# Second attention: softmax sums, their inverse and the output projection in another form

**Profiler page.** One profiled execution on the slowest core, in us unless ns is written; L12 is line 12 of the kernel. 1 busy time (PEld: TensorE's weight loads), 2 busy tenths in 40 slices (PEclk: granted clock), 3 DMA queues, 4 the chain that ended last, 5 costly groups with the idle time before them and its releaser, 6 DMA issues. The chain is left out here.

```text
span 3096.6 us, 49361 instructions
## 1 busy us (share of the span) xinstructions
PE 2754.1 (89%) x15616; PEld 1631.4 (53%) x15616; DVE 2261.9 (73%) x3851; ACT 1593.6 (51%) x2652; POOL 825.6 (27%) x735
## 2 busy tenths in 40 slices
PE   4888888887755799999999999999999987999998
PEld 2111111114533466566565665665665656888888
DVE  6999999996666788888888889888888752322222
ACT  2899999995311344444444444444444434444443
POOL 0000000003321544544544435445445320000000
PEclk7899999999887799999999999999999998999999
DMA  5311111100001000000000000000000001000000
GB/s 160 74 32 31 30 30 30 30 0 2 7 8 40 13 17 19 9 19 19 9 19 19 9 19 13 15 19 9 19 19 9 10 1 62 4 8 4 5 4 8
DMA packets 38906, 66.51 MB, mean 21 GB/s; under 512 B 4973, under 2 KB 23542, under 8 KB 38298
## 3 DMA queue, kind: packets, MB, share of 16 engines
q1 hardware_dynamic: 38810, 65.24, 7.5%
HBM read 37.70 MB, written 10.49 MB: 16 GB/s over the span
## 5 line engine op out<-in xcount | busy, mean ns | idle before, releaser
L357 DVE TENSOR_REDUCE s_neg_max<-s_scores 128x1 f32<-128x1024 f32 x512 | 597.5, 1214 | 35.4 <-PE s_scores L298 28.2
L382 ACT ACTIVATE s_exps<-s_scores,s_neg_max 128x1024 f32<-128x1024 f32 x512 | 569.7, 1115 | 58.2 <-DVE s_neg_max L357 54.3
L1274 DVE TENSOR_TENSOR s_exp_sum<-s_exp_sum,s_exps 128x512 f32<-128x512 f32 (+4 forms) x768 | 523.3, 724 | 19.0 <-PE s_outT L1084 14.8
L1173 ACT ACTIVATE s_exps<-s_scoresT 128x512 f32<-128x512 f32 (+3 forms) x640 | 287.1, 473 | 398.5 <-PE s_scoresT L1064 159.3
L298 PE MATMUL s_scores<-s_q_stack,s_k_stack 96*128 96x512 bf16 x1024 | 314.2, 393 | 86.3 <-ACT s_exps L382 49.8
L1232 DVE TENSOR_REDUCE s_max<-s_scores 128x1 f32<-128x132 f32 (+7 forms) x512 | 369.8, 750 | 25.9 <-PE s_scores L1038 20.2
L1063 PE MATMUL s_scoresT<-s_q,s_kHH 128*128 128x512 f32 (+3 forms) x768 | 339.8, 443 | 6.9 <-DMA s_q<-s_max_rows 1.7
L1520 ACT ACTIVATE s_hT<-s_ps_h,s_b 128x512 f32<-128x512 f32 x288 | 192.9, 691 | 225.1 <-PE s_ps_h L1453 224.3
L312 PE MATMUL s_post_acc<-s_exps,s_v_scaled 128*32 128x512 f32 x2048 | 275.9, 612 | 22.5 <-ACT post L372 21.8
L1607 DVE SCALAR_TENSOR_TENSOR s_acc<-s_ps_o,s_gates,s_acc 128x128 f32<-128x128 f32 x256 | 72.0, 344 | 304.1 <-PE s_ps_o L1466 304.1
L1084 PE MATMUL s_outT<-s_exps,s_v 128*64 128x512 f32 (+3 forms) x1280 | 293.6, 493 | 0.0
(11 more groups left out here) (198 smaller groups left out, 4684.0 us busy)
## 6 DMA issues: line engine op xcount, KB each, us to landing
s_h_batch<-hT SPq DMA_DIRECT2D x32, 512.0 KB, 3.3
s_q_stack<-q_parts SPq DMA_DIRECT2D x48, 192.0 KB
s_k_stack<-k_parts SPq DMA_DIRECT2D x48, 192.0 KB
s_w<-qkv_wT SPq DMA_DIRECT2D x32, 192.0 KB, 2.3
k_parts<-s_qk_parts SPq DMA_DIRECT2D x40, 128.0 KB, 2.4
q_parts<-s_qk_parts SPq DMA_DIRECT2D x24, 128.0 KB, 2.4
s_w<-w1T SPq DMA_DIRECT2D x1, 2304.0 KB, 9.0
s_w<-w2T SPq DMA_DIRECT2D x1, 2304.0 KB
```

Source lines behind the costliest of these rows:

```text
L357: nc.vector.tensor_reduce(nm[:, u % RING, h:h + 1], ps[n % RING][:], AX, ALU.max, negate=True).then_inc(max_ready, 1)
L382: nc.scalar.activation(e[:, u % RING, h, :], ps[n % RING][:], ACT.Exp, bias=nm[:, u % RING, h:h + 1], accum_out=den[:, u % RING, h:h + 1]) ...
L1173: nc.scalar.activation(out[:, 0:n_q], stp[r][:, 0:n_q], ACT.Exp, scale=SCALE).then_inc(st_free, 1)
L1274: nc.vector.tensor_tensor(esum[h][c][:, to], esum[h][c][:, to], e[h][RANK[m] % EB][:, of], ALU.add).then_inc(add_done, 1)
```

**Timings so far.**

| what | before |
|---|---|
| median of 3 runs | 3104.91 us (3101.33 to 3104.91) |
| profiled execution: time, span | 3098.44 us, 3096.6 us |
| the 31 bodies of the attention, 1090 to 2544 us | 1454 us |
| PE busy in them | 1408.87 us |
| DVE busy in them | 1208.43 us |
| ACT busy in them | 640.77 us |
| POOL busy in them | 642.46 us |

**Task.**

```python
k = jnp.concatenate([pm, k], axis=2)          # 4 persistent keys in front
v = jnp.concatenate([pm, v], axis=2)
scores = jnp.einsum('bhid,bhjd->bhij', q, k) * scale
scores = jnp.where(causal, scores, jnp.finfo(scores.dtype).min)
attn = jax.nn.softmax(scores, axis=-1)        # exp / sum over keys
out = jnp.einsum('bhij,bhjd->bhid', attn, v)
out = out.transpose(0, 2, 1, 3).reshape(b, n, heads * dim_head)
return out @ w_out.T
x = _layernorm(x + _L1_attn_ref(...), axis=-1)
```

**Modification.** The sum over the keys is taken with a block of 64 columns of ones as the stationary operand, each head on its own half of the array, so that every sum stands on the 64 rows of its head. It goes into the ring of the transposed scores. ACT takes one over it as exp(-ln(sum)); DVE multiplies `s_outT` by it on the way out of PSUM. One projection with the stacked weights of both heads then gives the result of both heads together, and DVE adds it to `x_tok` straight from PSUM; POOL's two additions go. The first half (`c` = 0) is handled at steps 7, 8 and 9 of the body, the second at steps 0, 1 and 3 of the next body.

```diff
+    SUMS_AT, NORM_AT, OUT_AT = (7, 0), (8, 1), (9, 3)
 # TensorE
-            def sums(n):
-                pe.wait_ge(add_done, (n + 1) * NA)
+            def sums(n, c):
+                pe.wait_ge(add_done, n * NA + LAST_ADD[c] + 1)
+                s, _ = st_use()
+                for h in range(2):
+                    last = nc.tensor.matmul(s[rows(h), 0:CH], ones[:], esum[h][c][:], start=True, stop=True, skip_group_check=True)
+                last.then_inc(st_full, 1)
+
+            def proj_out(n, c):
+                pe.wait_ge(oT_done, n * 2 + c + 1)
                 s = sa_use()
-                for h in range(2):
-                    for i in range(NI):
-                        last = nc.tensor.matmul(s[:, (h * NI + i) * ONES:(h * NI + i + 1) * ONES], esum[h][i // TC][:, i % TC * P:(i % TC + 1) * P],
-                                                ones[:], start=True, stop=True)
+                for t in range(TC):
+                    last = nc.tensor.matmul(s[:, t * D:(t + 1) * D], oT[c][:, t * P:(t + 1) * P],
+                                            wo[:, bass.ds(n % NP1, 1), :].rearrange("q o f -> q (o f)"), start=True, stop=True)
                 last.then_inc(sa_full, 1)
-
-            def proj_out(n):
-                pe.wait_ge(oT_done, n * 2 + 2)
-                for half in range(2):
-                    s = sa_use()
-                    for t in range(TC):
-                        i = half * TC + t
-                        last = nc.tensor.matmul(s[:, t * 2 * D:(t + 1) * 2 * D], oT[:, i * P:(i + 1) * P],
-                                                wo[:, bass.ds(n % NP1, 1), :, :].rearrange("q o h f -> q (o h f)"), start=True, stop=True)
-                    last.then_inc(sa_full, 1)
...
                             uses[m, h] = scores_t(before, 1 - p, h, m)
+                    if past is not None and m == SUMS_AT[1]:
+                        sums(past, 1)
...
+                    if past is not None and m == OUT_AT[1]:
+                        proj_out(past, 1)
+                    if before is not None and m == SUMS_AT[0]:
+                        sums(before, 0)
+                    if before is not None and m == OUT_AT[0]:
+                        proj_out(before, 0)
...
                     max_turn(n, 1)
-                if before is not None:
-                    sums(before)
-                    proj_out(before)
+                else:
+                    sums(before, 1)
+                    proj_out(before, 1)
 # ScalarE
-            def out_copy(n, c):
-                wait_if(act, x_done, n * 2)
-                act.wait_ge(pv_done, n * 2 * NB + (2 * TC if c == 0 else 2 * NB))
-                nc.scalar.activation(oT[:, c * CH:(c + 1) * CH], po[c][:], ACT.Copy).then_inc(oT_done, 1)
+            def reciprocals(n, c):
+
+                use, r = st.next()
+                act.wait_ge(st_full, use + 1)
+                wait_if(act, oT_done, n * 2 + c - 1)
+                nc.scalar.activation(rec[c][:], stp[r][:], ACT.Ln).then_inc(st_free, 1)
+                act.wait_ge(st_free, use + 1)
+                nc.scalar.activation(rec[c][:], rec[c][:], ACT.Exp, scale=-1.0).then_inc(rec_done, 1)
+
+            act.preload_act_table_set("natural_log_exp_and_others")
 # VectorE: instead of recip() and proj_out(n)
+            def normalise(n, c):
+                dve.wait_ge(rec_done, n * 2 + c + 1)
+                dve.wait_ge(pv_done, n * 2 * NB + (2 * TC if c == 0 else 2 * NB))
+                nc.vector.tensor_tensor(oT[c][:], po[c][:], rec[c][:], ALU.mult).then_inc(oT_done, 1)
+
+            def add_out(n, c):
+                s, _ = full()
+                x = x_tok[:, bass.ds(n // NP1 * NI + c * TC, TC), :]
+                nc.vector.tensor_tensor(x, x, s[:, 0:CH].rearrange("q (t f) -> q t f", f=D), ALU.add).then_inc(sa_free, 1)
 # GpSimd
-            def add_out(n, pairs_split):
-                pool.wait_ge(kl_done, pairs_split * 2)
-                for half in range(2):
-                    use, _ = sar.next()
-                    heads = o_tok[half]
-                    pool.wait_ge(sa_free, use + 1)
-                    nc.gpsimd.tensor_tensor(heads[:, :, 0, :], heads[:, :, 0, :], heads[:, :, 1, :], ALU.add).then_inc(heads_added, 1)
-                    pool.wait_ge(heads_added, n * 2 + half + 1)
-                    x = x_tok[:, bass.ds(n // NP1 * NI + half * TC, TC), :]
-                    nc.gpsimd.tensor_tensor(x, x, heads[:, :, 0, :], ALU.add).then_inc(x_done, 1)
```

More of the change, by code:

```diff
@@ L818, in attention1 @@
     NA = len(ADDS)
-    ONES = S // (2 * NI)
+    LAST_ADD = [max(a for (m, _, _), a in ADD_OF.items() if BLOCKS[m][0] == c) for c in range(2)]
     EB = 4
@@ L833, in attention1 @@
     QK_AT = {1: 0, 2: 1}
-    TURN_AT, COPY_AT = 10, 9
+    TURN_AT = 10
+    SUMS_AT, NORM_AT, OUT_AT = (7, 0), (8, 1), (9, 3)
     STACKS_AT = {-1: [(0, 0), (0, 1)], 0: [(0, 2)], 1: [(0, 3)], 2: [(1, 0)], 3: [(1, 1)], 4: [(1, 2)], 5: [(1, 3)]}
-    SA_USES = 2 * (1 + 2 + 2 * len(USES) + 2 + 1)
-    ST_USES = 2 * (2 * NB + 2)
+    SA_USES = 2 * (1 + 2 + 2 * len(USES) + 2)
+    ST_USES = 2 * (2 * NB + 2 + 2)
     rows = lambda h: slice(h * HD1, (h + 1) * HD1)
@@ L854, in attention1 @@
         w, hb = two("w", [P, 3, P]), two("h_batch", [P, NPM + S])
-        rope, wo = sb("rope", [P, 2, S]), sb("out_w_by_head", [P, NP1, 2, D])
+        rope, wo = sb("rope", [P, 2, S]), sb("out_w", [P, NP1, D])
         t1, sh, qk32 = two("t_cos", [P, S]), two("t_sin", [P, S]), two("qk32_", [P, S])
@@ L865, in attention1 @@
         mt = two("max_rows", [NI, P], F32R)
-        o_tok = two("o_tok", [P, TC, 2, D])
-        rec, ones, oT = sb("recip", [P, NI, 2]), sb("ones", [P, ONES]), sb("oT", [P, S])
+        rec, ones, oT = two("recip", [P, CH]), sb("ones", [P, HD1]), two("oT", [P, CH])
         idb, maskq, maskk = sb("ident_bf", [P, P], BF16), sb("mask_qk", [P, P], BF16), sb("mask_kq", [P, P], BF16)
@@ L887, in _ @@
                 sp.dma_start(pmv[:], d["pm_v"]).then_inc(pm_loaded, 16)
-                sp.wait_ge(wo_zero, 1)
-                for h in range(2):
-                    sp.dma_start(wo[rows(h), :, h, :], d["attn_wT"][rows(h)]).then_inc(wo_loaded, 16)
+                sp.dma_start(wo[:], d["attn_wT"]).then_inc(wo_loaded, 16)
                 sp.wait_ge(rope_loaded, 16)
-                sp.wait_ge(wo_loaded, 32)
+                sp.wait_ge(wo_loaded, 16)
                 sp.wait_ge(pm_loaded, 48)
@@ L953, in pairs, with second @@
             body(None, 0, NPAIR - 1, None)
+        def second(before):
+            if before is None or (isinstance(before, int) and before == 0):
+                return None
+            return before - 1
         def now(eng, x):
@@ L980, in body @@
                         st.next(), st.next()
+                    if second(before) is not None and m == SUMS_AT[1]:
+                        st.next()
+                    if before is not None and m == SUMS_AT[0]:
+                        st.next()
                     if m == TURN_AT:
@@ L1089, in pv @@
                 last.then_inc(pv_done, 1)
-            def sums(n):
-                pe.wait_ge(add_done, (n + 1) * NA)
+            def sums(n, c):
[6 more added lines that the diff above has]
+                pe.wait_ge(oT_done, n * 2 + c + 1)
                 s = sa_use()
-                for h in range(2):
-                    for i in range(NI):
-                        last = nc.tensor.matmul(s[:, (h * NI + i) * ONES:(h * NI + i + 1) * ONES], esum[h][i // TC][:, i % TC * P:(i % TC + 1) * P],
-                                                ones[:], start=True, stop=True)
+                for t in range(TC):
+                    last = nc.tensor.matmul(s[:, t * D:(t + 1) * D], oT[c][:, t * P:(t + 1) * P],
+                                            wo[:, bass.ds(n % NP1, 1), :].rearrange("q o f -> q (o f)"), start=True, stop=True)
                 last.then_inc(sa_full, 1)
-            def proj_out(n):
-                pe.wait_ge(oT_done, n * 2 + 2)
-                for half in range(2):
-                    s = sa_use()
-                    for t in range(TC):
-                        i = half * TC + t
-                        last = nc.tensor.matmul(s[:, t * 2 * D:(t + 1) * 2 * D], oT[:, i * P:(i + 1) * P],
-                                                wo[:, bass.ds(n % NP1, 1), :, :].rearrange("q o h f -> q (o h f)"), start=True, stop=True)
-                    last.then_inc(sa_full, 1)
             def body(n, p, before, ahead):
                 uses = {}
+                past = second(before)
                 for m in range(NB + 2):
@@ L1190, in body @@
                             exps(before, h, m)
+                    if past is not None and m == SUMS_AT[1]:
+                        reciprocals(past, 1)
+                    if before is not None and m == SUMS_AT[0]:
+                        reciprocals(before, 0)
                     if n is not None:
@@ L1193, in body @@
```

(31 more changed lines are left out.)

14 lines of the change are left out of this document (2 added, 12 removed).

**After the run.** New time over old: 1.0076, so slower.

The changed kernel takes 3129.46 us (median of 4 runs, 3125.1 to 3133.38) against 3104.91 us before (4 runs, 3101.33 to 3111.26): the ratio is 1.0076, with a 95% interval of 1.0055 to 1.0098. It is slower by 24.5 us; 3061 was forecast.

The account below looks back on a forecast made before the run. TensorE was taken to set the pace of the second attention's 31 bodies: 3105 - 28 (0.9 us a body) - 12 (overlap, slack, less GpSimd) - 4 (shorter tail) gave 3061 us, range 3012 to 3092.

Parts of the forecast that it names:

- What was removed: End of each body: the 32 records of sums and projection go, 6.84 us of TensorE with no wait.
- The wait that comes back: Start of each body: TensorE waits 1.7 us for the second head's maxima through ScalarE and a DMA, now uncovered.
- The size of the added work: Per body on TensorE: two sums together 2.16 us and the projection's 16 records about 2.1, in all 4.26 us.
- That the added work costs its own length: Each body: the added sums and projection lengthen it by their TensorE time, 4.26 us, as TensorE sets the pace.
- The granted clock: TensorE's clock in the bodies: the prediction had no term for any change of it.
- The 12 us for steps with slack and for less GpSimd: Bodies: overlapping records, added work in steps where TensorE waited for VectorE, and fewer GpSimd additions save 12 us.
- the path named for a slower kernel: Body start and step 7: ScalarE's four 0.60 us passes expose 2.4 us a body, ending near 3145 us; slower 0.07.
- The tail: Behind the last body: a shorter tail saves 4 us.

Follow-up runs that it names:

- two edits: Changed kernel with the first half's projection and addition moved to step 10 (3107.14 us), or the second head's row of maxima left out (3099.76 us); both together 3096.02 us.
- the thin projection: Changed kernel with only one of the projection's four matmuls done at steps 3 and 9: 3097.09 us, ratio 0.9975 to the kernel before.

**Why the prediction was wrong.**

The cause first. The change took 6.8 us of TensorE's work from the end of each of the 31 bodies and put 4.3 us into steps 0 to 9. There, from step 3 on, VectorE stands behind GpSimd for long stretches, and in the changed kernel TensorE waits for it in nearly every body, at step 5 and before the projection at step 9; before, it waited in every second body only, at step 5 alone. VectorE's additions of two SBUF operands run up to the end of GpSimd's instructions: a pair that takes 0.76 us alone took 4.12. The number that shows it: with GpSimd's product with the sine table cut to 8 of 1024 columns in both kernels, the changed one took 2994.91 us and the one before 3036.95, so the change is 42 us faster; with the whole product it is 24.5 us slower. TensorE's half clock adds to it: without the bodies that it touches, the change makes a body 0.53 us longer (46.77 to 47.30) instead of 1.16 on average.

**What was removed: right.** 6.84 us of TensorE at the end of a body was the estimate; the first scores of the next body start 6.70 us sooner, counted from the copy of the maxima.

**The wait that comes back: right in size.** 1.7 us in each body was expected for the second head's row of maxima, and TensorE is recorded waiting 54.0 us in 30 bodies, 1.8 each. Its remedy would have been misjudged. With that row left out, the first three steps got shorter by 0.12 us only, because TensorE then waited 52.5 us for ScalarE, whose copies and exponentials had been covered by the same work. The time fell by 29.7 us, but the 1.8 us a body weren't what came back: at the full clock a body got shorter by 0.33 us, and the time at the half clock fell from 113.4 to 65.4 us.

**The size of the added work: right.** Two sums at 1.08 us and two halves of a projection at 1.15, where 4.26 us in all was expected.

**That the added work costs its own length: this step failed.** The sum was carried by TensorE's time alone, since TensorE was the busiest engine, with VectorE at 1208 of 1454 us. That is an average over a body. In steps 3 to 10 of the kernel before VectorE was already busy for 19.70 of 19.80 us, and for 21.88 of 21.98 in every second body; its idle time lay elsewhere. What the added work cost, by how much later TensorE comes to the next step, means over 31 bodies: the sum at step 0, 1.1 us; steps 1 and 2, 0.55; the projection at step 3, 1.1; steps 4 to 6, 0.2; the sum at step 7, 0.9; the projection at step 9, 2.45; less 0.2 behind it. That is 6.1 us instead of 4.26, and 5.6 in bodies at the full clock. Step 9 is the largest error: its eight records take 1.15 us, and TensorE stood 1.4 us before them in nearly each body (42.6 us in 30) for VectorE's product with 1/sum, which itself came behind a pair of additions held by GpSimd and behind the maxima. With that projection moved to step 10, the body was 0.68 us shorter and the kernel took 3107.14 us.

The kernel before had the same collisions between the two engines, but half of its bodies escaped the one that mattered. In 14 of them the pair of additions at step 3 started 0.02 or 0.03 us ahead of GpSimd's first instruction and took 2.95 us; in 16 it started behind it and took 4.9 to 5.1 us, up to the end of the sine product, and TensorE waited about 2.3 us more for the maxima. The changed kernel puts an addition of 0.68 us in front of this pair, and it comes behind GpSimd's instruction in each of 30 bodies (4.0 to 4.2 us in nearly all). Whether the addition alone does that isn't shown: cut to 0.19 us, it still left the pair 0.6 us behind. A later pair, 4.03 us long in the changed kernel and 4.06 before, cost the kernel before nothing at step 9, where no result of VectorE was waited for; now the product with 1/sum stands behind it. At the full clock GpSimd's sine product cost a body 1.3 us before and 3.2 after.

**The granted clock: at nothing in the sum.** TensorE ran at its half clock (1.2 GHz) for 51.2 us of the bodies before and 113.4 after. Over the 28 bodies between the first and the last two, the change costs 1.42 us a body, and 0.53 in bodies at the full clock; the other 0.9 come with the half clock. No run changed the clock by itself.

**The 12 us for steps with slack and for less GpSimd: wrong in sign.** The prediction counted on steps in which TensorE already waited for VectorE, and on VectorE running freer with GpSimd's additions gone. The additions that went (187 us of GpSimd in the bodies, 652.69 to 465.60) had collided at the start of a body, with the split of the queries: that instruction fell from 1701 to 1220 ns, 30 us in all. VectorE has time to spare there: in the changed kernel it is busy 5.6 us of the first 11.3. The collisions in the middle stayed.

**ScalarE: the path named for a slower kernel was the smaller part.** Its passes laid open at the start of a body and at step 7 were to cost 2.4 us. The logarithm and the exponential take 597 and 631 ns a pass, as estimated. With the second half's two passes, those at the start of a body, on 4 columns instead of 512, the body took 48.40 us instead of 48.39, and at the full clock 46.85 instead of 47.30, so 0.45 us. The passes of step 7 weren't tested. The Trainium skill (ScalarE: Activation LUTs, section "Table sets: the hidden batching unit") has both functions in one table set, so that one load serves both; the trace agrees, with one load of 1283 ns at the start of the attention.

**The tail: right in sign, half the size.** 4 us was expected, and the time behind the last body fell by 8.7 (591.0 to 582.3).

In sum, a body at the full clock: 6.9 us gone from its end, 1.8 us of wait back, 5.6 us for the added work instead of 4.26, so 0.5 us longer where 0.9 us shorter was expected; the rest of the 1.16 us is the lower clock. With GpSimd's sine product thinned in both kernels the body is 1.00 us shorter (1.30 at the full clock). The account by TensorE's time alone fits a kernel in which TensorE sets the pace from step to step, and this one didn't have that in its middle.

**What to carry to other kernels.**

Look at the busy share of the second engine in the very steps that receive the work, not over the stage: 83% was 99% there. Ask of every new result whether the busiest engine waits for it right away; an engine that runs late without anyone waiting costs nothing until then. An instruction's time in the rows may be a wait: where the same shape takes 0.4 us in one place and 2 us in another, find out which engine it shares something with, and take work from that engine before moving work about. Look at more than one body before taking it for the rule, and compare bodies at the same granted clock: a mean over all of them mixes what a change does with what the clock does. Here it hid that two edits' gains add up (0.62 and 0.33 us alone, 0.92 together, at the full clock).

**What the runs showed that I had not expected.**

Thinning VectorE's additions to x_tok by 0.5 us each gave nothing, since the additions behind them grew by the same 0.5 us (4.05 to 4.55). The engine was busy 96% of steps 3 to 10, and giving it 1 us less to do there made the body no shorter (48.55 against 48.39 us; at the full clock 47.26 against 47.30).

GpSimd's two products with the sine table, 4.8 us of a body on an engine that is busy a third of the time, were worth 134.6 us in the changed kernel (3129.46 to 2994.91, the latter a single run) and 68 to 71 in the kernel before (3104.91 or 3107.87 to 3036.95). They are 2.4 to 2.5 us long each.

In the kernel before, 0.08 us in the order of two starts (0.03 us ahead or 0.05 behind GpSimd's instruction) decided over 2.2 us of a body, and the two cases took turns from body to body.

TensorE's waits are not enough to say how long it runs at its lower granted clock (1.2 instead of 2.4 GHz). It was 7.3 and 27.3 us of the bodies in the two kernels with the thin product (TensorE busy 99% and 96%), 51.2 in the one before (97%) and 113.4 in the changed one (91%). But with TensorE busy 90 or 91% of the time it was also 133.1 us with the thin projection, 65.4 with the second head's row left out, and 38.2 with ScalarE's first copies moved back besides. What decides it wasn't tested.
